# Windowed attention on one NeuronCore: the mix with the values as the stationary operand, its output already turned, and GpSimd scaling the probabilities first in its step

**Trace summary.** The page is one execution under the profiler, slowest core; times in us unless marked ns, Lnnn a source line. Parts: engine busy times, 40 slices in busy tenths (PEclk is TensorE's granted clock), DMA queues, the critical chain, the costliest instruction groups (busy, mean ns, idle before and its releaser), DMA issues. The chain is left out here.

```text
span 2085.4 us, 52503 instructions
## 1 busy us (share of the span) xinstructions
PE 1863.5 (89%) x20373; PEld 1362.1 (65%) x20373; DVE 1667.8 (80%) x2496; ACT 1373.8 (66%) x2231; POOL 1209.2 (58%) x996
## 2 busy tenths in 40 slices
PE   4176679999999999998999999999999999999994
PEld 2144446777776767776777776777766777677774
DVE  7986578888887888887888887888887888888874
ACT  3033457777776777776777776777776777777763
POOL 2214376666666666665566664666666666666641
PEclk7588999999999999999999999999999999999997
DMA  0002022222222222222223222223222222222220
GB/s 26 11 0 84 1 57 65 65 59 76 72 69 65 62 59 76 64 71 72 52 60 84 72 61 59 59 62 87 72 52 68 60 79 72 63 72 53 60 60 21
DMA packets 95123, 124.23 MB, mean 60 GB/s; under 512 B 27916, under 2 KB 42192, under 8 KB 94928
## 3 DMA queue, kind: packets, MB, share of 16 engines
q1 hardware_dynamic: 94928, 121.55, 23.0%
HBM read 20.03 MB, written 1.05 MB: 10 GB/s over the span
## 5 line engine op out<-in xcount | busy, mean ns | idle before, releaser
L1427 POOL TENSOR_TENSOR local_roped<-local_roped,local_turned 128x1024 f32<-128x1024 f32 x192 | 454.1, 2365 | 166.0 <-DVE local_roped L1484 150.9
L1420 POOL TENSOR_TENSOR local_turned<-local_normed,local_tables 128x512 f32<-128x512 f32 x384 | 500.4, 1324 | 0.1
L1418 POOL TENSOR_TENSOR local_hold_p<-all_zero 128x1 f32<-128x1 f32 x192 | 117.5, 612 | 470.0 <-DVE local_normed L1478 464.4
L1107 PE MATMUL psum<-front_wqkv,local_xs_t 128*128 128x512 f32 x768 | 370.3, 605 | 1.5 <-DVE local_probs L1526 0.8
L1472 DVE TENSOR_REDUCE local_sums<-local_squares 128x16 f32<-128x1024 f32 x192 | 233.3, 1215 | 167.3 <-ACT local_squares L1313 167.3
L1351 ACT COPY front_k_t<-psum 64x1024 f32<-64x1024 f32 x192 | 193.1, 1006 | 102.7 <-PE psum L1120 101.6
L1484 DVE TENSOR_TENSOR local_roped<-local_normed,local_tables 128x1024 f32<-128x1024 f32 x192 | 238.5, 1242 | 12.4 <-DVE local_normed L1478 4.2
L1116 PE MATMUL psum<-front_wqkv,local_xs_t 128*128 128x512 f32 x384 | 201.0, 605 | 52.3 <-DVE local_hid_t L1489 42.8
L1478 DVE TENSOR_TENSOR local_normed<-psum,local_rnorm 128x1024 f32<-128x1024 f32 x192 | 231.0, 1203 | 9.5 <-ACT local_rnorm L1320 9.5
L1388 ACT COPY local_q_t<-psum 128x1024 f32<-128x1024 f32 x96 | 97.2, 1013 | 208.9 <-PE psum L1120 208.9
L1313 ACT ACTIVATE local_squares<-psum 128x1024 f32<-128x1024 f32 x192 | 196.4, 1023 | 56.7 <-PE psum L1107 54.4
(11 more groups left out here) (207 smaller groups left out, 3224.4 us busy)
## 6 DMA issues: line engine op xcount, KB each, us to landing
front_v_span<-local_v_rows SPq DMA_DIRECT2D x576, 128.0 KB, 2.4
front_v_span<-local_v_rows SPq DMA_DIRECT2D x380, 64.0 KB, 2.0
front_wqkv<-in_L_ffn_Wqkv SPq DMA_DIRECT2D x18, 512.0 KB, 3.6
front_wo<-in_L_ffn_Wo SPq DMA_DIRECT2D x6, 512.0 KB, 4.8
front_w<-in_L_ffn_W SPq DMA_DIRECT2D x6, 341.0 KB
rwkv_xin<-in_L_attn_x SPq DMA_DIRECT2D x2, 512.0 KB, 4.1
all_rotary<-in_rotary SPq DMA_DIRECT2D x1, 1024.0 KB, 6.3
out<-final_y SPq DMA_DIRECT2D x2, 512.0 KB, 3.2
```

Source lines behind the costliest of these rows:

```text
L1107: mm = pe.matmul(dst[:, c:c + 512], xs_t[:, t.s, 0:P], wqkv[:, part * INNER + c:part * INNER + c + 512], start=True, stop=True)
L1420: pool.tensor_tensor(heads(turned[:])[:, :, half:half + HALF], heads(normed[:, which, t.s, :])[:, :, HALF - half:HEAD_DIM - half], tab[:, ...
L1427: pool.tensor_tensor(roped[:, which, t.s, :], roped[:, which, t.s, :], turned[:], ALU.add).then_inc(roped_done, 1)
```

**Old kernel.**

| | before |
|---|---|
| measured, median of 3 | 2081.84 us |
| profiled execution | 2087.21 us, span 2085.4 us |
| TensorE matmul busy | 1863.5 us, 89% |
| TensorE weight loads busy | 1362.1 us, 65% |
| VectorE busy | 1667.8 us, 80% |
| ScalarE busy | 1373.8 us, 66% |
| GpSimd busy | 1209.2 us, 58% |
| mean granted TensorE clock | 0.961 of full |
| main DMA queue | 94928 packets, 121.55 MB, 23.0% of 16 engines |
| moves of values, 576 of 128 KB | median 2.4 us to landing |

**Reference program.**

```python
def local_attention(q, k, v):            # 16 heads of 64, windows of 32 rows
    bq, bk, bv = windows(q), windows(k), windows(v)
    bk2, bv2 = look(bk), look(bv)        # the window before and this one: 64 keys
    sim = jnp.einsum('bhwie,bhwje->bhwij', bq, bk2) * QK_SCALE
    sim = jnp.where(mask, -jnp.finfo(sim.dtype).max, sim)
    attn = jax.nn.softmax(sim, -1)
    return jnp.einsum('bhwij,bhwje->bhwie', attn, bv2)

def attn_layer(x, Wqkv, qs, ksc, Wo):
    q, k, v = split(x @ Wqkv)            # 128 -> 3 x 1024
    q, k = rotary(l2norm(q) * qs), rotary(l2norm(k) * ksc)
    return merge_heads(local_attention(q, k, v)) @ Wo
...
for i in range(6):
    x = attn_layer(shift_tokens(x), ...) + x
    x = ffn_layer(shift_tokens(x), ...) + x
```

**Patch.**

- The mix takes 128 x 128 of `v_span` as the stationary operand and 32 columns of turned probabilities as the moving one. Its output is already turned, so `turn_mixed` and its eight transposes go; ScalarE copies it straight into `o_t`.
- GpSimd multiplies the probabilities by the inverse sums, first in its step, ahead of `turn_probs`; VectorE's scaling of the mix goes.
- `k_t` loses its zeros: each similarity product becomes two, of 64 rows of the array and 64 output columns.
- `v_span` changes its layout, so a row of a value move is cut into eight runs of 64 elements (256 bytes).
- Orders on all engines change; `q_t`, `probs_t` and `o_t` have two buffers. The sums are taken for tile p1, right after its exponentials; two waiting chunks of the hidden layer move to the next step.

```diff
-        self.k_t = st.sbuf("k_t", [P, 2, PAIRS, 2, WINDOW + P])
-        self.v_span = st.sbuf("v_span", [P, 2, WINDOWS, 2, PAIRS * HEAD_DIM])
+        self.k_t = st.sbuf("k_t", [P, 2, PAIRS, WINDOW + P])
+        self.v_span = st.sbuf("v_span", [P, 2, WINDOWS, PAIRS, 2, HEAD_DIM])
...
         by_head = lambda t: t.rearrange("p (h o) -> p h o", o=1).to_broadcast([P, HEADS, HEAD_DIM])
+        halved = lambda t: t.rearrange("p (e c d) -> p e c d", e=2, d=HEAD_DIM)
+        by_parity = lambda t: t.rearrange("p (c e d) -> p e c d", e=2, d=HEAD_DIM)
+        by_pair = lambda t: t.rearrange("p (c d) -> p c d", c=PAIRS)
...
-                        sp.dma_start(v_span[e * SPAN:e * SPAN + WINDOW, t.s, 0, e, :],
-                                     v_rows[P - WINDOW:P, t.s, e, :]).then_inc(v_kept[t.s], 16)
+                        sp.dma_start(v_span[e * SPAN:e * SPAN + WINDOW, t.s, 0, :, e, :],
+                                     by_pair(v_rows[P - WINDOW:P, t.s, e, :])).then_inc(v_kept[t.s], 16)
...
-                            sp.dma_start(v_span[(e + 1) * SPAN - n:(e + 1) * SPAN, t.s, w, e, :],
-                                         v_rows[(w + 1) * WINDOW - n:(w + 1) * WINDOW, t.s, e, :]).then_inc(v_moved[t.s], 16)
+                            sp.dma_start(v_span[(e + 1) * SPAN - n:(e + 1) * SPAN, t.s, w, :, e, :],
+                                         by_pair(v_rows[(w + 1) * WINDOW - n:(w + 1) * WINDOW, t.s, e, :])).then_inc(v_moved[t.s], 16)
...
                             rows = slice(w * WINDOW, (w + 1) * WINDOW)
-                            mm = pe.matmul(sim_ps[rows, c * 2 * SPAN:(c + 1) * 2 * SPAN], q_t[:, c, rows],
-                                           k_t[:, t.s, c, :, w * WINDOW:w * WINDOW + SPAN],
-                                           start=False, stop=(c == PAIRS - 1), skip_group_check=True)
+                            for e, half in enumerate(halves):
+                                mm = pe.matmul(head(sim_ps, c, e)[rows], q_t[half, t.s, c, rows],
+                                               k_t[half, t.s, c, w * WINDOW:w * WINDOW + SPAN],
+                                               start=False, stop=(c == PAIRS - 1), skip_group_check=True)
                     mm.then_inc(sim_psum, 1)
...
+                def claim(dst, column, start):
+
+                    pe.matmul(dst[:, 0:1], consts.ident_b[:], column, start=start, stop=start, skip_group_check=True)
+
+                def mix(t, chunks):
+
+                    for c in chunks:
                         for w in range(WINDOWS):
                             rows = slice(w * WINDOW, (w + 1) * WINDOW)
-                            mm = pe.matmul(kv_ps[rows, c * P:(c + 1) * P], probs_t[:, c, rows],
-                                           v_span[:, t.s, w, :, c * HEAD_DIM:(c + 1) * HEAD_DIM], start=True, stop=True)
+                            mm = pe.matmul(kv_ps[:, c * P + w * WINDOW:c * P + (w + 1) * WINDOW],
+                                           v_span[:, t.s, w, c].rearrange("p e d -> p (e d)"), probs_t[:, t.s, c, rows], start=True, stop=True)
                     mm.then_inc(mix_psum, 1)
-
-                def turn_mixed():
-                    for c in range(PAIRS):
-                        mm = pe.transpose(turn_ps[:, c * P:(c + 1) * P], mixed[:, c * P:(c + 1) * P], consts.ident[:])
-                    mm.then_inc(ot_psum, 1)
...
                         up((0, 1), up_psum)
+                    if p2:
+                        if m1:
+                            pe.wait_ge(ot_ready, m1.N + 1)
+                        elif p1:
+                            pe.wait_ge(k_normed, p1.N + 1)
+                        project(p2, 1, kv_ps, wk_loaded, k_psum)
+                    if m2:
+                        if pair(m4):
+                            pe.wait_ge(xn_done, 4 * m4.M + 4)
+                        elif p2:
+                            pe.wait_ge(xst_ready, p2.N + 1)
+                        elif pair(m5):
+                            pe.wait_ge(ffn_added, TILES + m5.M)
+                        pe.wait_ge(ot_ready, m2.N + 1)
+                        project_out(m2)
                     if p1:
...
-                    if m2:
-                        if pair(m4):
-                            pe.wait_ge(xn_done, 4 * m4.M + 4)
-                        elif pair(m5):
-                            pe.wait_ge(ffn_added, TILES + m5.M)
-                        pe.wait_ge(ot_ready, m2.N + 1)
-                        project_out(m2)
-                    if p1:
                         pe.wait_ge(qt_ready, p1.N + 1)
                         pe.wait_ge(k_roped, p1.N + 2)
                         if pair(m6):
                             pe.wait_ge(hid_done, 3 * m6.M + 3)
                         turn_qk(p1, K, kt_psum)
-                    if p2:
-                        if m1:
-                            pe.wait_ge(mixed_done, m1.N + 1)
-                        elif p1:
-                            pe.wait_ge(k_normed, p1.N + 1)
-                        project(p2, 1, kv_ps, wk_loaded, k_psum)
-                    if p1:
                         pe.wait_ge(v_ready, 2 * p1.N + 1)
                         values(p1, 1)
-                    if m1:
-                        pe.wait_ge(mixed_done, m1.N + 1)
+                        if p2:
+                            pe.wait_ge(q_normed, p2.N + 1)
+                        elif t:
+                            pe.wait_ge(sim_sub, t.N + 1)
+                        onto_mask(p1)
+                    if t:
                         if p1:
                             pe.wait_ge(kt_ready, p1.N + 1)
                         elif pair(m6):
                             pe.wait_ge(hid_done, 3 * m6.M + 3)
-                        else:
-                            pe.wait_ge(pt_ready, m1.N + 1)
-                        turn_mixed()
-                    if p1:
-                        if p2:
-                            pe.wait_ge(q_normed, p2.N + 1)
-                        else:
-                            pe.wait_ge(sim_sub, t.N + 1)
-                        onto_mask(p1)
+                        pe.wait_ge(probs_normed, t.N + 1)
+                        turn_probs(t)
...
-                    if p3:
-                        pe.wait_ge(xs_copied, p3.N + 1)
-                        if m2:
-                            pe.wait_ge(wo_added, m2.N + 2)
-                        pe.transpose(small_ps[:, 0:P], xs[:, p3.s, :], consts.ident[:]).then_inc(xst_psum, 1)
-                    if p1:
-                        pe.wait_ge(kt_ready, p1.N + 1)
-                        similarities(p1, lower)
-                    if t:
-                        if m1:
-                            pe.wait_ge(ot_ready, m1.N + 1)
-                        pe.wait_ge(exp_done, t.N + 1)
-                        turn_probs(t)
-                    if pair(m3):
-                        pe.wait_ge(wo_added, m3.N + 2)
-                        if p3:
-                            pe.wait_ge(xst_ready, p3.N + 1)
-                        elif m2:
-                            pe.wait_ge(wo_added, m2.N + 2)
-                        else:
-                            pe.wait_ge(ffn_added, TILES + m3.M - 1)
-                        dst = small_ps[:, 0:DIM]
-                        pe.matmul(dst, consts.shift[:, 0, :], xb[:, :, m3.j + 1, DIM // 2:DIM], start=True, stop=False)
-                        pe.matmul(dst, consts.shift[:, 1, :], xb[:, :, m3.j, DIM // 2:DIM], start=False, stop=True).then_inc(shift_psum, 1)
...
                     if p1:
+                        pe.wait_ge(kt_ready, p1.N + 1)
+                        claim(sim_ps, zero_b[:], False)
+                        similarities(p1, lower)
+                    if p3:
+                        if pair(m6):
...
                         similarities(p1, upper)
                     if t:
                         if p2:
                             pe.wait_ge(k_normed, p2.N + 1)
+                        elif m1:
+                            pe.wait_ge(ot_ready, m1.N + 1)
                         pe.wait_ge(pt_ready, t.N + 1)
                         pe.wait_ge(v_moved[t.s], MOVES * (t.M + 1))
                         mix(t, lower)
-                    if p2:
-                        if t:
-                            pe.wait_ge(pt_ready, t.N + 1)
-                        pe.wait_ge(q_roped, p2.N + 2)
-                        turn_qk(p2, Q, qt_psum)
-                    if t:
                         mix(t, upper)
+                    if pair(m3):
+                        pe.wait_ge(wo_added, m3.N + 2)
+                        if p3:
+                            pe.wait_ge(xst_ready, p3.N + 1)
...
+                    if p2:
+                        if t:
+                            pe.wait_ge(pt_ready, t.N + 1)
+                        elif p1:
+                            pe.wait_ge(kt_ready, p1.N + 1)
+                        pe.wait_ge(q_roped, p2.N + 2)
```

(181 more changed lines are left out.)

11 lines of the change are left out of this document (4 added, 7 removed).

**Effect.** The kernel now needs 39.0% more time.

The changed kernel takes 2922.09 us (2881.23 to 2942.52, 4 runs) against 2083.05 before: ratio 1.390, 95% interval 1.378 to 1.403. The ratio compares fast runs alone, 2881.23 and 2911.53 us at clocks of 0.800 and 0.794, where the other two had 0.785 and 0.787.

A forecast was written before the change was run, and what follows sets the result against it. The prediction took TensorE to bound the 96-tile stage: -1.0 for turns, +4.6 for mix loads and +1.2 for similarities make +4.8 us a tile, times 96 = +460 us, so 2540 us, between 2370 and 2710.

The forecast's parts named there:

- TensorE sets the pace, so only its sum counts: 96-tile stage: TensorE busy 288.59 of 300 us, 18.75 us a tile; changes on VectorE, ScalarE and GpSimd lie beside that limit.
- A 128-column load takes 107 ns, so the mix takes 6.8 us a tile: Mix on TensorE: 64 wide loads a tile at an estimated 107 ns, 6.8 us against 2.2 before, so +4.6 us.
- The similarities cost 1.2 us more: Similarities on TensorE: 64 pairs become 128, between nothing and +2.2 us a tile; +1.2 taken.
- The turns' 1.04 us a tile fall away: TensorE: the eight turns of the mixed output are removed, saving 1.04 us a tile.
- Smaller value moves might fill the queue: Value moves: eight 256-byte pieces a row could fill the 23% busy queue, a second limit widening the range upward only.
- The way to the other side: Mix on TensorE: wide loads hide fully, mix stays 2.2 us, turns gone, giving 1985 us; 9% chance of faster.

**Why the prediction was right on the side and wrong on the size.**

**Main cause.** The kernel got 839 us slower because the mix now loads 128 x 128 weights for only 32 streamed columns. That costs twice. The loads themselves, at full clock, account for the step from 2002.04 us (the mix alone put back to 32-column loads and 128 streamed columns, the turns of its output left out) to 2430.74 us (wide loads, but up to 128 columns streamed behind each): 429 us. The granted clock, which falls to 0.50, 1.2 GHz, in the thin mix, accounts for the step from there to 2922.09 us: 491 us that vanished when the same loads were followed by up to four times the columns (451 to 512 us by the four runs of the changed kernel). The mean clocks of the three profiled runs were 0.957, 0.967 and 0.785. The two steps make 920 us; 81 of them come back from the rest of the change, with the turns gone.

**TensorE sets the pace, so only its sum counts: right.** It idled 2.89 of 300 us after the change. The turns of the probabilities, which need GpSimd's new multiply, had no idle time of TensorE before them. That multiply took 1.90 us; the prediction had 2.4, which is what an addition of the same size takes.

**A 128-column load takes 107 ns, so the mix takes 6.8 us a tile: the step that failed.** At full clock it came near: with up to 128 columns streamed, a pair took 114 ns and a mix 7.3 us. But the sum priced every load at the clock of the kernel before, 0.99, and took for granted, without a reason, that the changed kernel keeps it. It does not. In the changed kernel the clock fell to 0.50 inside the mixes, where pairs went from 112 to 213 ns; over the run about half of the pairs ran so, and a mix took 10.8 us on average. In the profiled runs the clock cost (2942.52 - 2432.55) / 96 = 5.3 us a tile. Of that, 10.8 - 7.3 = 3.5 lie in the mix. The other 1.8 lie mostly in the work behind it, which still ran at half clock: over the run, the turns of queries and keys were busy 278.6 us instead of 202.5, and their projections 429.8 instead of 359.0. The sum had nothing for either part.

**The similarities cost 1.2 us more: wrong, they got cheaper.** The prediction took a value between side by side (nothing more) and one after the other (+2.2 us). 128 pairs, with 64 rows by 32 columns loaded and 64 columns streamed, took 1.75 us a tile, where 64 pairs with 128 rows and 128 streamed columns took 2.16: 13.7 ns a pair against 34. In the trace eight of the new pairs start 6 to 7 ns apart, where before it was four and then about 90 ns until the next. So they overlap more than before; the change also halves the streamed columns, and no run shows how much of the gain is due to that and how much to the two row halves. With this term at -0.4 the forecast would have been about 2390 us, further off. With the measured 7.3 us for the mix as well it would have been about 2430, which is what the kernel takes when more columns are streamed and the clock holds. The error of this term hid a part of the larger one; that was luck.

**The turns' 1.04 us a tile fall away: consistent, no run shows it alone.** 7.3 - 2.2 for the mix, - 1.04 for the turns and - 0.4 for the similarities make + 3.7 us a tile. The kernel with up to 128 columns streamed, where the clock holds, lies (2430.74 - 2084.28) / 96 = 3.6 above the kernel before.

**Smaller value moves might fill the queue: they did not.** The main queue carried 4.6 times the packets in 1.3 times the DMA engines' time: 21.3% of the changed kernel's span, and 31.3% of the shorter one with the mix put back to its narrow form. Neither made TensorE wait in these layers.

**The way to the other side, wide loads that hide fully and 1985 us: did not come.** At full clock too the wide mix took 7.3 us, not 2.2.

**What to carry to other kernels.**

Put the operand with few columns on the loading side and the one with many on the streaming side: here 128 loaded for 32 streamed cost 0.11 us a pair at full clock, where 32 loaded for 128 streamed, in four column groups, cost 0.034. When a change lowers the columns streamed per load in a long run of pairs, as in the 64 of this mix, price it at both levels of the granted clock, with the work behind it as well; a TensorE row that shows no idle time is no proof that the clock will hold. If the operands can't be swapped, streaming surplus columns into space that is overwritten afterwards is worth a try: here up to 128 columns fitted under a load of 128.

**What the runs showed that was not expected.**

- TensorE's clock halved with its matmul and load rows busy without a break (2.00 of 2.00 us in every window of the mix). The Trainium skill (TensorE: Matmul & The Clock Gate, HAM oscillation) tells of the clock falling in gaps where matmuls wait for data; here there is no gap in the rows, only thin streaming, and the measurement decides.
- Streaming up to four times the columns cost nothing at full clock (112 ns from one pair to the next with 32 columns and with up to 128) and made the kernel faster, 2922.09 to 2430.74 us.
- Halving the clock nearly doubled a wide pair with 32 columns, from 112 to 213 ns, so such a stretch loses almost all that the clock loses.
- Products of 64 rows by 32 columns, issued in alternation to the two row halves, came at 13.7 ns a pair. The Trainium skill (TensorEngine Tiling (Array Packing), Key Properties) says that tiles can load and multiply in parallel; the trace agrees.
